# A decoder's first expert stage: order of its products, and tiles summed by VectorE from PSUM

### What is the reference?

```python
x = x + _L0_attn_ref(_layernorm(x), ...)
x = x + _L0_xattn_ref(_layernorm(x), ctx_1024, ...)
x = x + _L0_ffn_ref(_layernorm(x), w_gate, w_in, w_out)     # the stage of the change
x = x + _L1_attn_ref(_layernorm(x), ...)
x = x + _L1_xattn_ref(_layernorm(x), ctx_1024, mask, ...)    # uses keys and mean values of the context
x = x + _L1_ffn_ref(_layernorm(x), ...)

def _L0_ffn_ref(x, w_gate, w_in, w_out):                     # HIDDEN 512, NUM_EXPERTS 8, TOP_K 2
    xt = x.reshape(-1, D)
    logits = (xt @ w_gate.T).astype(jnp.float32)
    top_logits, top_idx = jax.lax.top_k(logits, TOP_K)
    top_gates = jax.nn.softmax(top_logits, axis=-1).astype(x.dtype)
    gates = (jax.nn.one_hot(top_idx, E) * top_gates[..., None]).sum(axis=1)
    y = jnp.zeros_like(xt)
    for e in range(E):
        h = xt @ w_in[e].T
        y = y + gates[:, e:e + 1] * (h @ w_out[e].T)
    return y.reshape(B, S, D)
```

### Which lines change?

The order of TensorE's stream in the stage becomes: summed weights of experts 0 to 3, transposes of the first half of the tokens, expert 4, transposes of the second half, logits (now into bank 6), experts 5 to 7, the tiles' products, and only then the keys' products. The mean values' products move ahead, between the two halves of the query projection of the first layer's cross attention. On ScalarE the tanh stands ahead of the rounded weights and of the keys' copies; the rounding of the last stage's weights goes between the tiles from tile 4 on, and GpSimd's remainders of expert 0 go to a later stage. GpSimd's addition and VectorE's reduction of a tile are gone: ScalarE scales four experts from one bank into one of four buffers, one semaphore count for each expert, and VectorE multiplies the other four from the second bank and adds them to those, one instruction for each expert, then sums the four in two additions and adds the sum to x. The additions of one tile are interleaved with the multiplications of the next.

```diff
-        prod = big[:, 0:2048].rearrange("p (i e d) -> p i e d", i=2, e=E0)
+        prod = big[:, 0:2048].rearrange("p (i e d) -> p i e d", i=4, e=E0 // 2)
...
@@ GpSimd
-            weights_rest(0, 0)
-            weights_rest(0, 1)
-            for n in range(NT):
-                pool.wait_ge(s("ff0_pa"), n + 1)
-                pool.wait_ge(s("ff0_pd"), n + 1)
-                pool.tensor_tensor(prod[:, n % 2, 0:4, :], prod[:, n % 2, 0:4, :], prod[:, n % 2, 4:8, :], ALU.add
-                                   ).then_inc(s("ff0_ps"), 1)
...
-                    if k == 3 and b + 1 < E1:
-                        weights_rest(b + 1, 0)
-                    if k == 11 and b + 1 < E1:
-                        weights_rest(b + 1, 1)
+                    if k == 3 and b < E1:
+                        weights_rest((b + 1) % E1, 0)
+                    if k == 11 and b < E1:
+                        weights_rest((b + 1) % E1, 1)
...
@@ ScalarE
+                if hf == 0:
+                    act.wait_ge(s("ctx_vm"), 1)
+                    act.activation(vmean[:, :, :], ps[:, 5, :].rearrange("p (b d) -> p b d", b=B), ACT.Copy
+                                   ).then_inc(s("ctx_vme"), 1)
...
+            summed_weights(0)
             for hf in range(2):
                 evacuate_xnT("ff0", hf)
-            for hf in range(2):
-                act.wait_ge(s("ctx_k1"), hf + 1)
-                act.activation(k1hi[:, hf * HALF:hf * HALF + HALF], ps[:, 6 + hf, :], ACT.Copy).then_inc(s("ctx_hi"), 1)
-            act.wait_ge(s("ctx_vm"), 1)
-            act.activation(vmean[:, :, :], ps[:, 5, :].rearrange("p (b d) -> p b d", b=B), ACT.Copy
-                           ).then_inc(s("ctx_vme"), 1)
...
+            summed_weights(1)
...
-            act.wait_ge(s("ld_w1"), 32)
-            rounded_weights(range(1))
             act.wait_ge(s("ff0_dif"), 1)
             act.activation(dif[:, :], dif[:, :], ACT.Tanh).then_inc(s("ff0_th"), 1)
             act.wait_ge(s("ff0_cw"), 1)
             for n in range(NT):
                 act.wait_ge(s("ff0_y"), n + 1)
-                if n >= 2:
-                    act.wait_ge(s("ff0_red"), n - 1)
+                if n >= 4:
+                    act.wait_ge(s("ff0_red"), n - 3)
                 for e in range(E0 // 2):
-                    last = act.activation(prod[:, n % 2, e, :], ps[:, 2 * (n % 2), e * D:e * D + D], ACT.Copy,
-                                          scale=cw[:, n * E0 + e:n * E0 + e + 1])
-                last.then_inc(s("ff0_pa"), 1)
-            rounded_weights(range(1, E1))
+                    act.activation(prod[:, n % 4, e, :], ps[:, 2 * (n % 2), e * D:e * D + D], ACT.Copy,
+                                   scale=cw[:, n * E0 + e:n * E0 + e + 1]).then_inc(s("ff0_pa"), 1)
+                if n == 4:
+                    act.wait_ge(s("ld_w1"), 32)
+                if n >= 4:
+                    rounded_weights((n - 4) // 2, n % 2)
+            for hf in range(2):
+                act.wait_ge(s("ctx_k1"), hf + 1)
+                act.activation(k1hi[:, hf * HALF:hf * HALF + HALF], ps[:, 6 + hf, :], ACT.Copy).then_inc(s("ctx_hi"), 1)
+            for e in range(2, E1):
+                for side in range(2):
+                    rounded_weights(e, side)
...
@@ VectorE
+            def weighted(n, j):
+                dve.wait_ge(s("ff0_pa"), E0 // 2 * n + j + 1)
+                both = prod[:, n % 4, j, :]
+                return v.scalar_tensor_tensor(both, ps[:, 2 * (n % 2) + 1, j * D:j * D + D],
+                                              cw[:, n * E0 + E0 // 2 + j:n * E0 + E0 // 2 + j + 1], both,
+                                              ALU.mult, ALU.add)
             for n in range(NT + 1):
-                if n < NT:
-                    dve.wait_ge(s("ff0_y"), n + 1)
-                    v.tensor_tensor(prod[:, n % 2, 4:8, :], ps[:, 2 * (n % 2) + 1, :].rearrange("p (e d) -> p e d", d=D),
-                                    cw[:, n * E0 + 4:n * E0 + 8].unsqueeze(2).broadcast_to([P, E0 // 2, D]), ALU.mult
-                                    ).then_inc(s("ff0_pd"), 1)
-                if n >= 1:
-                    m = n - 1
-                    dve.wait_ge(s("ff0_ps"), m + 1)
-                    v.tensor_reduce(yT[:, m * D:m * D + D], prod[:, m % 2, 0:4, :].rearrange("p e d -> p d e"), AX.X, ALU.add
-                                    ).then_inc(s("ff0_red"), 1)
-                    dve.wait_ge(s("ff0_red"), m + 1)
-                    own.mark(v.tensor_tensor(x[:, m, :], x[:, m, :], yT[:, m * D:m * D + D], ALU.add))
-                    if m == NT // 2:
-                        ln_stats("at1", 0)
+                m, p = n - 1, prod[:, (n - 1) % 4, :, :]
+                beside = n < NT
+                if beside:
+                    own.mark(weighted(n, 0))
+                if m >= 0:
+                    dve.wait_ge(s("ff0_pd"), m + 1)
+                    own.wait(beside)
+                    own.mark(v.tensor_tensor(p[:, 0:2, :], p[:, 0:2, :], p[:, 2:4, :], ALU.add))
+                if beside:
+                    own.mark(weighted(n, 1))
+                if m >= 0:
+                    own.wait(beside)
+                    own.mark(v.tensor_tensor(p[:, 0, :], p[:, 0, :], p[:, 1, :], ALU.add))
+                if beside:
+                    own.mark(weighted(n, 2))
+                if m >= 0:
+                    own.wait(beside)
+                    v.tensor_tensor(x[:, m, :], x[:, m, :], p[:, 0, :], ALU.add).then_inc(s("ff0_red"), 1)
+                if beside:
+                    weighted(n, 3).then_inc(s("ff0_pd"), 1)
+                if n == NT // 2 + 1:
+                    dve.wait_ge(s("ff0_red"), NT // 2)
+                    ln_stats("at1", 0)
...
@@ TensorE (the query projection of the cross attention, inside its loop over hf)
+                if hf == 1:
+                    pe.wait_ge(s("ctx_vme"), 1)
                 pe.matmul(ps[:, 4 + hf, :], wx0[:, 0, :], xnT[:, hf * HALF:hf * HALF + HALF], start=True, stop=True
                           ).then_inc(s("xa0_q"), 1)
+                if hf == 0:
+                    for b in range(B):
+                        for k in range(TPB):
+                            last = pe.matmul(ps[:, 5, b * D:b * D + D], mean_w[:, :], v1_tok[:, TPB * b + k, :],
+                                             start=(k == 0), stop=(k == TPB - 1))
+                    last.then_inc(s("ctx_vm"), 1)
...
@@ TensorE (the expert stage)
-            for e in range(E0):
-                ...
-            for hf in range(2):
-                transpose_xn("ff0", hf)
-            pe.wait_ge(s("we_ev"), 2)
-            pe.wait_ge(s("ln_xnT"), ln("ff0", 2) + 2)
+            summed_weights(range(0, 4))
+            transpose_xn("ff0", 0)
+            summed_weights(range(4, 5))
+            transpose_xn("ff0", 1)
             for n in range(NT):
-                last = pe.matmul(ps[:, 4, n * E0:n * E0 + E0], xnT[:, n * P:n * P + P], wgate0[:, :], start=True, stop=True)
+                if n % 4 == 0:
+                    pe.wait_ge(s("ln_xnT"), ln("ff0", 2) + n // 4 + 1)
+                last = pe.matmul(ps[:, 6, n * E0:n * E0 + E0], xnT[:, n * P:n * P + P], wgate0[:, :], start=True, stop=True)
             last.then_inc(s("ff0_lg"), 1)
+            summed_weights(range(5, E0))
+
+            for n in range(NT):
+                if n >= 2:
+                    pe.wait_ge(s("ff0_pa"), E0 // 2 * (n - 1))
+                    pe.wait_ge(s("ff0_pd"), n - 1)
+                for k in range(2):
+                    if n == 0:
+                        pe.wait_ge(s("we_ev"), k + 1)
+                    last = pe.matmul(ps[:, 2 * (n % 2) + k, :], xnT[:, n * P:n * P + P], we0[:, 4 * k:4 * k + 4, :],
+                                     start=True, stop=True)
+                last.then_inc(s("ff0_y"), 1)
+
+            pe.wait_ge(s("ff0_dif"), 1)
             for hf in range(2):
                 pe.matmul(ps[:, 6 + hf, :], wctx[:, 3, :], ctxT[:, hf * HALF:hf * HALF + HALF], start=True, stop=True
                           ).then_inc(s("ctx_k1"), 1)
...
```

More of the change, by code:

```diff
@@ L38, in mark, with wait @@
         self.n += 1
-    def wait(self):
-        self.engine.wait_ge(self.semaphore, self.base + self.n)
+    def wait(self, behind=0):
+        self.engine.wait_ge(self.semaphore, self.base + self.n - behind)
     def step(self, instruction):
@@ L655, in _, with summed_weights @@
                                ).then_inc(s("xa0_th"), 1)
-            for k in range(2):
+                if hf == 0:
+                    act.wait_ge(s("ctx_vm"), 1)
+                    act.activation(vmean[:, :, :], ps[:, 5, :].rearrange("p (b d) -> p b d", b=B), ACT.Copy
+                                   ).then_inc(s("ctx_vme"), 1)
+            def summed_weights(k):
                 act.wait_ge(s("we_pe"), 4 * (k + 1))
@@ L659, in _, with rounded_weights @@
                                ACT.Copy).then_inc(s("we_ev"), 1)
+            summed_weights(0)
```

(42 more changed lines are left out.)

### Where does the old version spend its time?

The page is one execution under the profiler, slowest core; times in us unless marked ns, Lnnn a source line. Parts: engine busy times, 40 slices in busy tenths (PEclk is TensorE's granted clock), DMA queues, the critical chain, the costliest instruction groups (busy, mean ns, idle before and its releaser), DMA issues.

```text
span 506.4 us, 8238 instructions
## 1 busy us (share of the span) xinstructions
PE 442.2 (87%) x2662; PEld 341.1 (67%) x2662; DVE 345.5 (68%) x945; ACT 308.7 (61%) x605; POOL 145.3 (29%) x212
## 2 busy tenths in 40 slices
PE   2898999978983898569898897999999999999994
PEld 1576777747731686457777665687878787878783
DVE  3567777596379575567778767868676776768663
ACT  1577677541255433135666476877787878787881
POOL 7282201222065200134654431222222222222222
PEclk9999999998797899859999999999999999999998
DMA  8214441000400000000111002020202112020201
GB/s 298 67 45 140 133 135 31 1 1 2 166 1 0 0 2 1 0 21 23 33 30 25 23 1 83 1 85 0 84 1 85 28 56 72 12 85 0 83 2 41
DMA packets 14053, 24.03 MB, mean 47 GB/s; under 512 B 4000, under 2 KB 10784, under 8 KB 12608
## 3 DMA queue, kind: packets, MB, share of 16 engines
q1 hardware_dynamic: 13584, 22.71, 14.0%
q10 hardware_dynamic: 432, 0.85, 0.4%
HBM read 19.29 MB, written 0.59 MB: 39 GB/s over the span
## 4 chain that ended last, share of the span: by engine, by line
PE 36%; issue 7%; DVE 6%; POOL 2%; ACT 2%; POOLq 0%; DVEq 0%
PE ps L1676 5%; PE ps L1714 4%; PE ps L1713 4%; PE ps L1712 4%; PE ps L1678 4%; PE ps L1677 4%; DVE masked L918 2%; POOL xnT L506 2%; PE ps L1385 2%; PE ps L1342 2%; PE ps L1653 1%; PE ps L1352 1%; DVE odif L953 1%; ACT bigr L769 1%; PE ps L1397 1%
## 5 line engine op out<-in xcount | busy, mean ns | idle before, releaser
L1176 DVE TENSOR_TENSOR bigr<-ps,bigr 128x512 fp32r<-128x512 f32 x128 | 86.1, 688 | 51.6 <-ACT ps L770 51.6
L769 ACT ACTIVATE bigr<-ps,b 128x512 fp32r<-128x512 f32 x128 | 90.0, 703 | 32.3 <-PE ps L1678 32.3
L631 ACT ACTIVATE big<-ps 128x512 f32<-128x512 f32 (+1 forms) x128 | 69.0, 549 | 47.8 <-PE ps L1352 45.9
L770 ACT ACTIVATE ps<-ps,b 128x512 f32<-128x512 f32 x128 | 86.8, 678 | 0.0
L506 POOL TENSOR_TENSOR xnT<-xnT,big 128x512 f32<-128x512 f32 x32 | 41.4, 1293 | 148.6 <-DVE big L1184 148.6
L1342 PE MATMUL ps<-bigr,qk 128*128 128x256 f32 (+1 forms) x256 | 63.1, 333 | 6.7 <-DVE nmax L925 2.8
L1676 PE MATMUL ps<-k1hi,w1hi 128*128 128x512 f32 x128 | 52.8, 412 | 2.7 <-DVE bigr L1176 2.3
L925 DVE TENSOR_REDUCE nmax<-ps 128x2 f32<-128x512 f32 x64 | 42.7, 688 | 17.3 <-PE ps L1342 16.8
L1342 PEld LDWEIGHTS ps<-bigr,qk 128*128 128x128 f32 x256 | 40.8, 198 | 20.3 <-issue 12.0
L1712 PE MATMUL ps<-bigr,w2hi 128*128 128x512 f32 x128 | 51.0, 398 | 0.0
L1678 PE MATMUL ps<-k1lo,w1hi 128*128 128x512 f32 x128 | 50.6, 395 | 0.0
(11 more groups left out here) (194 smaller groups left out, 802.4 us busy)
## 6 DMA issues: line engine op xcount, KB each, us to landing
big<-gates SPq DMA_DIRECT2D x8, 1024.0 KB, 4.7
bigr<-qk SPq DMA_DIRECT2D x112, 32.0 KB, 1.9
wi<-in_wi SPq DMA_DIRECT2D x4, 512.0 KB, 4.3
wo<-in_wo SPq DMA_DIRECT2D x4, 512.0 KB, 4.4
big<-in_sel SPq DMA_DIRECT2D x1, 1024.0 KB, 8.7
wo<-in_w SPq DMA_DIRECT2D x1, 1024.0 KB, 4.8
wi<-in_w SPq DMA_DIRECT2D x1, 1024.0 KB, 6.9
x<-in_x SPq DMA_DIRECT2D x1, 512.0 KB, 4.4
```

Of the source, the lines that this page charges most:

```text
L631: act.activation(prob[:, h % 8, c], ps[:, 2 + h % 2, c], ACT.Exp, scale=DH ** -0.5).then_inc(s(L + "_exp"), 1)
L769: act.activation(ghi[:, u % 2, c, :], ps[:, c, :], ACT.Gelu_apprx_tanh, bias=b1[:, u % E1, c:c + 1])
L770: act.activation(ps[:, c, :], ps[:, c, :], ACT.Gelu_apprx_tanh, bias=b1[:, u % E1, c:c + 1]).then_inc(s("ff1_gel"), 1)
L1176: v.tensor_tensor(glo[:, u % 2, c, :], ps[:, c, :], ghi[:, u % 2, c, :].bitcast(f32), ALU.subtract).then_inc(s("ff1_glo"), 1)
```

### What were the times without the change?

| | |
|---|---|
| time, median of 3 runs | 507.17 us (506.59 to 507.32) |
| the profiled execution's own time | 508.19 us |
| its span | 506.4 us |
| PE busy (matmul) | 442.2 us, 87% |
| DVE (VectorE) busy | 345.5 us, 68% |
| ACT (ScalarE) busy | 308.7 us, 61% |
| POOL (GpSimd) busy | 145.3 us, 29% |
| mean granted TensorE clock | 0.96 |

### What was predicted before the run?

The prediction took one chain (logits, gates on VectorE, tanh, eight tiles) to bound the stage, with gaps on TensorE. An earlier start of 6.4 us plus 1.5 in the tiles gave 7.9 us: 499.3 us, range 495.5 to 503.0.

### Did it help?

| | before | after |
|---|---|---|
| median | 506.88 us (504.77 to 507.32, 4 runs) | 499.2 us (497.32 to 501.95, 4 runs) |
| profiled execution's own time | 508.19 us | 498.79 us |
| its span | 506.4 us | 497.1 us |
| mean granted clock | 0.960 | 0.973 |
| GpSimd busy | 145.3 us | 134.9 us |

The account below looks back on a forecast made before the run.

Parts of the forecast that it names:

- The logits' copy: Ahead of the tiles: experts 5 to 7 behind the logits give 2.8 us, overlapped transposes about 1; copy at 128.9, not 132.64.
- The gates and the tanh: Between logits' copy and tiles: gates take 4.7 us, to 133.6; tanh and gates then about 0.5, to 134.1.
- The clock behind the logits: TensorE after the logits: if the clock falls to 0.50 again, 24 matmuls take 5.5, not 2.8 us; first products ready at 135.6.
- the 6.4 us of the forecast: Start of the tiles: they were to start 6.4 us earlier than the first scaling at 142.04.
- the forecast start: Start of the tiles: first tile's products with their copy ready at 135.6 us, instead of first scaling at 142.04.
- The tiles: Tile loop: 2.05 us per tile with two bank sets, about 18.2 us with last sums and statistics, 1.5 less than 19.7.
- The mean values' products: Ahead of the second query half: cost 0.5 to 1.5 us, but may keep the clock up behind them; zero in the sum.

### Why was the prediction right?

The forecast was 499.3 us; two sets of runs gave 499.2 and 498.51. The sum hit closer than its steps did, and in part by luck: the half clock that it counted on did not come, and the trace that it was measured from had lost about as much to half clock elsewhere.

**The main cause is the earlier start of the tiles.** In the two traces the stretch from the cross attention's second query product to the next layer's first product went from 48.86 to 38.13 us. Of the 10.73 us, 9.06 lie ahead of the first scaling of a tile and 1.67 in the tiles. The 9.06 are 4.97 up to the logits' copy, 0.00 in the gates on VectorE, 3.08 in the wait of the tanh behind them and 1.01 from the tanh to the first scaling. With the old way of summing put back into the changed kernel the start stayed at 16.41 us and only 1.72 us of the stretch were lost; with the tanh put back behind the first rounded weights the tiles started 6.3 us later and the kernel took 508.3 us, 9.1 more than with the whole change and no faster than the one before, and 7.9 of the 9.1 lie in the stretch; with the logits put back behind all summed weights they started 3.0 us later and it took 502.81 us. In the new order the tanh's place thus costs 7.9 us of the stretch, more than any other part that was put back, because the load of those weights is only issued when all summed weights are done, and landed at 137.69 us in that run. In the kernel before the tanh waited for something else, the copy of the mean values, whose products stood between the logits and the tiles. The places of the keys' products and of GpSimd's remainders were not tried by themselves; what they gave is read from the trace.

**The logits' copy** was forecast 3.7 us earlier, at 128.9. It came at 128.69 in a trace in which everything before the stage was 1.0 us later; against the second query product it came 4.97 us earlier (11.10 instead of 16.07 us). In the kernel before with only the new sums, whose clock did not fall ahead of the logits, that distance was 14.63 us: 3.5 us of the gain are the change, near the forecast, and 1.4 are the half clock of the one trace.

**The gates and the tanh** were forecast at 4.7 and about 0.5 us. From the copy to the last gate result it took 4.72 us, and to the first scaling 0.59 us more. The second figure holds a gain of 1.0 us that the forecast priced but did not name: the product of tanh and selection (64 elements wide) had taken 1.25 us beside a 1.27 us GpSimd operation and took 0.23 us with GpSimd idle. The Trainium skill, "SBUF — State Buffer", section "Who interferes with whom", calls the port pair that VectorE and GpSimd share an exclusive lock, over which a VectorE instruction with two SBUF inputs contends with a GpSimd instruction that reads SBUF, and says that the order of issue decides who is blocked. The trace before agrees: the VectorE instruction ended at 142.01, right behind the GpSimd one that had begun 0.1 us ahead of it. Its timeline:

```profile
140.66 1.27 POOL L452 TENSOR_TENSOR w1lo<-wo,w1hi 128x512 fp32r<-128x512 f32 x1 [15.91 <-ACT w2hi L674]
140.76 1.25 DVE L1021 SCALAR_TENSOR_TENSOR cw<-dif,selh 128x64 f32<-128x64 f32 x1 [3.40 <-ACT dif L679]
```

**The clock behind the logits** is the step that failed. The forecast let it fall to 0.50, so that the last 24 weight matmuls took 5.5 us and the first tile's products came at 135.6, later than the gates' 134.1. The clock stayed at 1.00 from 126 to 140 us, the 24 matmuls took 2.9 us, the first products began at 131.21, and the gates were what released the tiles. The start therefore gained 9.06 us between the traces where 6.4 was forecast: 1.4 us of the difference are this step, and 1.2 us are the copy of the logits, earlier against the query product than forecast. Why the clock did not fall was not tried. In the two traces in which it fell behind the logits (0.50 from 131.2 us before the change, and from 132.9 us with the new sums alone) TensorE had waited 0.88 us just ahead of them and did the keys' products behind them. In the run with the logits behind all summed weights the wait was 0.30 us, and the tiles' products followed; in the changed kernel there was no wait; in neither did the clock fall there.

**The trace of before had more half clock ahead of the tiles than the others.** Its clock also fell, from 117.6 to 121 us, at the cross attention's output, where it did not fall in any later trace. With the new sums alone in the kernel before, where nothing ahead of the tiles was changed, the start was 22.93 instead of 25.47 us. Measured from that, the changed kernel's start gains 6.5 us and, with 1.7 us in the tiles, the whole stretch 8.2 us, beside medians that moved by 7.7 and 8.4 us. So the 6.4 us of the forecast were near the typical gain, as far as one trace can stand for it, and that is luck: the forecast start was 2.6 us too late, for the clock and the copy, and was counted from a trace whose own start was 2.5 us late.

**The tiles** were forecast at 2.05 us each and 18.2 us in all, and took 2.20 us each (4.40 for two) and 18.03 us. The pitch did not get shorter at all: before it was 2.17 us. The terms were 1.96 us for the products, 0.35 to the first multiplication (a figure that it took from no row) and 1.8 for a tile's VectorE work, and measured 2.0, 0.40 and 1.9 with 0.1 of waits. What was gained is 1.3 to 1.5 us at the statistics in the middle, which had held all four engines up and now fit beside the products, and 0.3 us at the end, where a last tile takes 3.7 instead of 4.0 us. In four traces with the new sums and an undisturbed clock in the tiles, and in both with the old ones, the loop took 18.02 or 18.03, and 19.69 or 19.70 us.

**The mean values' products** were set at zero, with 0.5 to 1.5 us of cost and a clock kept up behind them. With them put behind the tiles the stretch changed by 0.16 us and the way from the first to the second query product by 0.01 us, and the clock stayed up without them too: zero was right, both reasons for it were not.

**What stays open** is the part behind the stage. The old sums in the changed kernel cost 4.2 us in the kernel's time though 1.7 in the stretch, and the new sums alone gained 1.7 in the loop and nothing in the kernel (ratio 1.0009, 0.9984 to 1.0033). In both traces the part from the next layer's first product to the last store's issue took longer, 343.1 and 341.4 us against 338.3 before the change and 338.6 after it, on instructions that neither edit touched. Followed product by product, the loss lies where the clock was lower. With the new sums alone the 3.1 us are 0.6 in the next layer's first products, 1.6 at 194 to 198 us and 0.9 at 208 to 217 us. With the old sums put back the two largest parts are 1.6 us at 188 to 193 us and about 1.5 us at 300 to 308 us. The 1.6 us are the same place of the program in both: TensorE waits 1.47 us for VectorE, as in every trace, and then its next four products took 1.93 us at half clock with the new sums alone and 1.13 us at full clock in the kernel before. So half clock is what made this part longer; why it falls there in some traces and not in others was not tried. The Trainium skill, "TensorE: Matmul & The Clock Gate", section "What's actually happening", calls the gate's observation free-running, not started by the kernel, so that its phase against the work varies. Six runs of the changed kernel, from 498.02 us at a mean clock of 0.973 to 502.56 at 0.960, fit that; no run here shows the phase itself.

### What carries over to other kernels?

Look first for what a short operation on the critical path stands behind in its engine's queue: one tanh behind a copy that waits for a load held back 6.3 us. When a loop's body is rewritten, compute its pitch from the chain through the shared buffers (products, first use, release); fewer engines in the chain left the pitch at 2.2 us here and paid only where the old chain broke. And before a gain of one per cent is read from two traces, compare the same stretch in both, and the clock in it, since one profiled run had 2.5 us of chance in it.

### What did the runs show of the hardware?

With 7.13 us of idle time on TensorE the next two tiles' products ran at half clock (5.48 instead of 3.73 us), and with 3.64 us of waiting the clock also fell, right behind it. Waits of 0.20 to 1.45 us between the tiles left it at 1.00. A wait of 1.47 us in the next layer was followed by half clock in three of the eight traces and by none in the other five; where it fell, the products behind it cost 1.6 to 1.7 us more. The same gap of 0.93 us ahead of the cross attention's output was followed by a fall in one trace (0.72 over 116 to 122 us) and by none in another (1.00), so a gap of that size has no fixed price.

VectorE's multiplication with addition from PSUM took 0.35 us for 128x128, against 0.29 us for a plain addition of that size in SBUF.
